# A two-layer attention and mixture-of-experts kernel: rows turned back in the slot of their put, one shared unit's matmuls moved, register loads split

## What was changed

The transposes that turn results back move from the slot after the put, where they stood behind gate and up, to the end of the slot of the put, and their wait on `y_put` goes up by two. ScalarE's copy of turned rows moves from between the two puts to the start of the next slot. Gate and up of the last shared unit move behind the matmuls of the token list and of the step rows. The registers of pairs 20 to 31 are loaded by VectorE and ScalarE in two parts of six pairs each, by VectorE at the start of slots 22 and 28.

```diff
--- before.py
+++ after.py
@@ -377,7 +377,7 @@
 
         def turned_back_in(slot):
 
-            pair = slot - 4 - SHARED
+            pair = slot - 3 - SHARED
             return range(twos_final(pair - 1), twos_final(pair)) if 0 <= pair < PAIRS else range(0)
 
         GU, DN, XT, YT, HT = (4, 5), (6, 7), (2, 3), (2, 3), (0, 1)
@@ -391,6 +391,7 @@
         LAST_SLOT = UNITS + 4
 
         MOST = 20
+        LATER = range(MOST, PAIRS, (PAIRS - MOST) // 2)
 
         def halves_of(u):
 
@@ -636,7 +637,7 @@
                 mm.then_inc(xt_done, 1)
 
             def turn_back(b, slot):
-                pe.wait_ge(y_put, 2 * (slot - 3 - SHARED))
+                pe.wait_ge(y_put, 2 * (slot - 2 - SHARED))
                 if b >= 2:
                     pe.wait_ge(y_odd if b % 2 else y_even, b // 2)
                 for i in range(2):
@@ -765,10 +766,10 @@
             rank_mm(1)
             starts_mm()
             shared_gate_up_mm(2)
+            token_list_mm()
+            step_rows_mm()
             pe.wait_ge(r_dve, 6)
             shared_gate_up_mm(3)
-            token_list_mm()
-            step_rows_mm()
 
             experts_of = {}
 
@@ -793,8 +794,6 @@
                     pe.wait_ge(wlo_ready, E)
                 if SHARED <= s < UNITS:
                     gate_up_mm(s, experts_of[pair])
-                for b in turned_back_in(s):
-                    turn_back(b, s)
                 for b in turned_in(s):
                     turn_rows(b)
                 if SHARED <= s - 1 < UNITS:
@@ -803,6 +802,8 @@
                     shared_down_mm(DOWN_IN[s])
                 if SHARED <= s - 2 < UNITS:
                     down_mm(s - 2, experts_of[s - 2 - SHARED])
+                for b in turned_back_in(s):
+                    turn_back(b, s)
 
 
 
@@ -1130,8 +1131,6 @@
                 pair = u - SHARED
                 if pair == 0:
                     dve.wait_ge(pad_ready, 1)
-                if pair == MOST:
-                    load_first_rows(MOST, PAIRS - MOST)
                 dve.wait_ge(xt_ready, twos_needed(pair))
                 if u >= SHARED + 2:
                     dve.wait_ge(gu_done, u - 1)
@@ -1215,6 +1214,9 @@
 
             for s in range(LAST_SLOT):
                 early = s <= LATE + 2
+                for first in LATER:
+                    if s == first + 2:
+                        load_first_rows(first, LATER.step)
                 if early:
                     for b in turned_in(s - 1):
                         low_rows(b)
@@ -1522,8 +1524,12 @@
             step_values(MOST - 4, 4)
             for s in range(LAST_SLOT):
                 done = s - 3 - SHARED
-                if done == MOST:
-                    step_values(MOST, PAIRS - MOST)
+                for first in LATER:
+                    if done == first:
+                        step_values(first, LATER.step)
+                for b in turned_back_in(s - 1):
+                    if b % 2:
+                        take_back(b)
                 for b in turned_in(s - 1):
                     high_rows(b)
                 if SHARED < s <= UNITS:
@@ -1532,9 +1538,6 @@
                     silu(s)
                 if 0 <= done < PAIRS:
                     put(s - 3, 0, rows_of[done][0])
-                for b in turned_back_in(s):
-                    if b % 2:
-                        take_back(b)
                 if 0 <= done < PAIRS:
                     put(s - 3, 1, rows_of[done][1])
             load_ln_exp()
```

## The computation

```python
def _clamped_swiglu(x, wg, wu, wd):
    g = jnp.clip(x @ wg.T, -ALPHA, ALPHA)
    u = jnp.clip(x @ wu.T, -ALPHA, ALPHA)
    return jax.nn.silu(g) * u @ wd.T
...
logits = flat @ router_w.T
scores = jnp.sqrt(jax.nn.softplus(logits))
_, idx = jax.lax.top_k(scores + expert_bias, K)          # K = 4 of E = 32
topv = jnp.take_along_axis(scores, idx, axis=1)
topv = topv / (topv.sum(axis=-1, keepdims=True) + 1e-20)
...
def body(acc, xs):
    wg, wu, wd, p = xs
    return (acc + p[:, None] * _clamped_swiglu(flat, wg, wu, wd), None)
out, _ = jax.lax.scan(body, jnp.zeros_like(flat), (gate_w, up_w, down_w, probs.T))
out = out + _clamped_swiglu(flat, shared_gate_w, shared_up_w, shared_down_w)
```

## Baseline

| | before |
|---|---|
| median of 3 runs | 247.15 us (246.21 to 248.19) |
| the profiled execution | 246.04 us, span 244.2 us |
| TensorE matmul busy | 195.9 us (80% of the span) |
| VectorE busy | 186.5 us (76%) |
| ScalarE busy | 139.8 us (57%) |
| GpSimd busy | 70.3 us (29%) |
| mean granted TensorE clock | 0.935 of full speed |

### Profiler output for the unedited kernel

How to read it: one execution, slowest core, us unless ns; L and a number is a source line. 1 busy time by engine, 2 the same in 40 slices (tenths; PEclk the granted TensorE clock), 3 DMA queues, 4 the chain that set the end, 5 groups by cost and what they waited for, 6 DMA issues and landing times.

```text
span 244.2 us, 5093 instructions
## 1 busy us (share of the span) xinstructions
PE 195.9 (80%) x1504; PEld 154.0 (63%) x1504; DVE 186.5 (76%) x506; ACT 139.8 (57%) x337; POOL 70.3 (29%) x77
## 2 busy tenths in 40 slices
PE   0399987698998597984789999999799998662950
PEld 0235433577996385763678999888788896541630
DVE  2889988889998869987688989976878775300894
ACT  2779996956886432331146776754465556602573
POOL 0000000050000000047777786000665766650000
PEclk9999999799999769599999999999999999987696
DMA  6895679433468200003333331000131222128933
GB/s 178 332 389 169 224 219 311 131 118 120 141 190 269 89 16 0 0 24 100 102 105 105 110 109 46 1 4 3 64 111 56 97 96 103 67 107 270 349 111 129
DMA packets 17016, 31.54 MB, mean 129 GB/s; under 512 B 2528, under 2 KB 10080, under 8 KB 16992
## 3 DMA queue, kind: packets, MB, share of 16 engines
q1 hardware_dynamic: 13920, 22.84, 28.5%
q0 software_dynamic: 3072, 8.39, 10.8%
HBM read 24.93 MB, written 6.29 MB: 128 GB/s over the span
## 4 chain that ended last, share of the span: by engine, by line
PE 43%; DVE 24%; ACT 12%; issue 7%; DMA 6%; POOL 6%; POOLq 0%; ACTq 0%; DVEq 0%; SPq 0%
PE bank L523 25%; DVE w_lo L848 5%; ACT w_hi L1331 3%; DVE front L1266 3%; PE bank L693 3%; PE bank L658 3%; PE bank L593 3%; POOL choice_rows L500 2%; PE bank L644 2%; POOL logit_work L475 2%; PE bank L634 2%; DMA w_hi<-choice_rows 2%; POOL cst L475 2%; PE bank L579 1%; DMA front<-in_x 1%
## 5 line engine op out<-in xcount | busy, mean ns | idle before, releaser
L1148 DVE TENSOR_SCALAR rings<-bank 128x512 f32<-128x512 f32 x36 | 24.7, 688 | 8.5 <-PE bank L523 8.1
L1493 ACT ACTIVATE rings<-bank 128x256 f16<-128x256 f32 x32 | 12.3, 383 | 31.3 <-PE bank L693 31.3
L1498 ACT ACTIVATE middle<-bank 128x256 f32 x64 | 24.4, 381 | 4.8 <-ACT middle L1498 4.7
L523 PE MATMUL bank<-rings,w_hi 128*128 128x128 f16 x256 | 26.1, 220 | 0.1
L523 PE MATMUL bank<-w_hi,oh 128*128 x128 | 23.7, 273 | 2.4 <-DVE rings L1148 1.6
L500 POOL DMA_INDIRECT choice_rows<-logit_work,home x16 | 16.0, 997 | 29.6 <-DVE logit_work L1176 25.9
L523 PE MATMUL bank<-rings,w_lo 128*128 128x128 f16 x128 | 23.8, 219 | 0.0
L523 PE MATMUL bank<-w_hi,logit_work 128*128 x128 | 23.6, 273 | 0.0
L475 POOL DMA_INDIRECT logit_work<-x_rows,token x16 | 16.2, 1010 | 24.8 <-DVE token L1104 20.2
L848 DVE SCALAR_TENSOR_TENSOR w_lo<-front,w_hi 128x768 f16<-128x768 f32 x24 | 22.2, 947 | 0.7 <-ACT w_hi L1331 0.6
L523 PEld LDWEIGHTS bank<-rings,w_hi 128*128 x256 | 20.0, 98 | 2.0 <-issue 0.9
(11 more groups left out here) (194 smaller groups left out, 511.0 us busy)
## 6 DMA issues: line engine op xcount, KB each, us to landing
front<-in_experts SPq DMA_DIRECT2D x24, 384.0 KB, 3.5
w_hi<-choice_rows SPq DMA_DIRECT2D x8, 512.0 KB, 7.6
logit_work<-in_experts SPq DMA_DIRECT2D x8, 384.0 KB, 3.9
front<-in_x SPq DMA_DIRECT2D x2, 512.0 KB, 4.6
x_rows<-z_sb SPq DMA_DIRECT2D x8, 128.0 KB, 2.8
out<-front SPq DMA_DIRECT2D x8, 128.0 KB, 1.7
cst<-in_consts SPq DMA_DIRECT2D x1, 740.5 KB, 7.6
middle<-in_expand SPq DMA_DIRECT2D x1, 576.0 KB, 4.9
```

Of the source, the lines that this page charges most:

```text
L523: mm = pe.matmul(dst, lefts[c][a_], rights[c][b_], start=(c == 0 and a_ + b_ == 0), stop=(c == n - 1 and a_ == 1))
L1148: dve.tensor_scalar(gu[:, u % 2, :], source[:, :], most, -most, ALU.min, ALU.max).then_inc(clipped, 1)
L1493: act.activation(hTs[:, u % 3, 0, :], bank[HT[u % 2]][:, 0:2 * P], ACT.Copy).then_inc(hth_ready, 1)
L1498: act.activation(yd[:, :, bass.ds(row, W)], bank[DN[u % 2]][:, i * DC * W:(i + 1) * DC * W].rearrange("p (c n) -> p c n", c=DC), ACT.Copy, ...
```

## Expected

The prediction took TensorE to bound the kernel where the change acts, at 2.64 us a slot. From 247.15 us, plus 17.4 of stalls, less 1.5 for loads and 1.0 at the end, it forecast 262 us, range 256 to 268.

## Timing with the edit

Slower: a run takes 7.3% more time than it did.

The changed kernel takes 264.24 us (median of 4 runs, 263.38 to 266.22), the kernel before, run beside it, 246.68 us (246.2 to 248.19): a ratio of 1.0733 with a 95% interval of 1.0695 to 1.077, or +17.6 us. The profiled execution has a span of 262.6 us, 18.4 us more than before.

What follows compares the result with a forecast made beforehand.

Steps and rivals of the forecast that it cites:

- main term: In slots that turn back, TensorE waits for ScalarE's puts behind same-slot silu: period 3.98 us, +17.4 us in all.
- The count of stalls: Sixteen sets are turned back, 13 of them in slots that still have gate and up: 13 x 1.34 us.
- The gift of 1.5 us from the split loads: TensorE's stall of 1.56 us behind VectorE's register load would be given back, about 1.5 us.
- a lower clock: With the longer idle stretches, a lower clock could add to the forecast sum; no size given.
- The moved shared unit: Gate and up of the last shared unit, moved, would fill idle TensorE time; counted as nothing.
- The tail: At the end, the copy at 207.47 and the last eight scatters should come about 1 us earlier.
- The stall itself: Per slot, TensorE has 0.88 us of other work in a 2.22 us chain, so it stalls 1.34 us.

## Review

### Why the prediction held in its main term, and where it failed

**The main cause, as forecast: a wait that hangs on the same slot's work.** A slot is one round of the engines' loops. With turning back at the end of the slot, TensorE waits for two puts that ScalarE does only behind silu, which needs the clip, which needs gate and up of this same slot. Turning back starts 2.22 us after gate and up end (171.04 to 173.26 us in the changed kernel's trace), while TensorE has only about 0.88 us of other work. The prediction read the same 2.22 us in the trace of before, where the slots run out and no further work hides the chain. The period became 4.03 us, forecast 3.98. The difference is that four transposes after a stall take 0.49 us until the next matmul starts and not 0.44. With turning back alone moved the kernel took 260.41 us, 14.0 more than before. With the whole change, but the puts at the start of ScalarE's slot, it took 243.98 us: 20.3 below the change, with nothing altered on TensorE. TensorE's idle time ahead of turning back was 2.2 us before, 16.5 us in the change and 1.3 us with the puts first. So what costs is that the puts stand behind silu of the same slot, and not the place of turning back in itself.

**How such a wait shows.** In the profile page of the changed kernel turning back has only 10.5 us of busy time for its 64 transposes; its cost stands as 16.5 us of idle time before it, put down to ScalarE's puts. The Trainium skill's page "Perfetto Trace Analysis", section "The 4-stage abstract model", sets the wait for semaphores apart from the execution of an instruction; the trace agrees.

**The count of stalls was one too high.** The prediction took 13 sets that are turned back in slots with gate and up, 13 x 1.34 = 17.4 us. But a stall costs time only if gate and up of a further slot stand behind it. The set turned back in slot 35, the last slot with gate and up, has none behind it, and there the kernel before waited for the same puts. Twelve slots are left, and each is 1.39 us longer (4.03 instead of 2.64): 12 x 1.39 = 16.7 us.

**Small waits of before were not taken off.** The prediction added its stalls to slots that had waits of their own. Slots 22 to 35 of before already held 3.4 us above their floor of 2.64 us (2.20 without turning back), 1.8 of them in slot 24. The stalls swallowed these.

**The gift of 1.5 us from the split loads did not come.** The prediction read TensorE's 1.56 us of idle time before 172.29 us as a wait for VectorE's load of 24 registers; the profile names VectorE as the releaser. But TensorE loads 24 registers of its own at the start of the same slot, and what it needed of VectorE was ready at 170.57 us, before it fell idle at 170.73. With VectorE's and ScalarE's loads split in two and nothing else changed, VectorE's clip came 1.4 us earlier, TensorE stood still for 1.57 us all the same, and the kernel took 246.02 us against 246.43, no difference. In the change this load falls behind the stall, where it costs 1.53 us, and the lower clock that followed made gate and up 1.42 us longer. With TensorE's load put ahead of its wait in the changed kernel the time fell by 2.9 us, to 261.32 us. The prediction said that a lower clock could add to its sum; it did so in one of the twelve slots.

**The moved shared unit was counted as nothing and cost 2.4 us.** The prediction had gate and up of the last shared unit, moved behind the token list's matmuls, fill idle time of TensorE. Before, they ran at 101 to 104 us, while TensorE waited for VectorE to finish the list's operand at 103.7. Moved, they run at 107.0 to 110.8 us at a granted clock of 0.50 (0.61 before), and VectorE's clip of them waits 1.91 us, ahead of all that the slots need of VectorE. What they left behind in the changed kernel was an idle stretch of 2.84 us. The edit alone took 248.81 us against 246.43. In the changed kernel the slots start 2.91 us later, with this edit alone 2.50 (at slot 9). The difference need not come from the other edits: in the two kernels that alter the change only inside the slots (TensorE's load ahead of its wait, the puts first) they start 2.30 and 2.47 us later at slot 9. One profiled execution of each is kept, so the cause of this spread stays open.

**The tail was right.** The tail is what follows the last gate and up. The copy of the set of pair 28 and with it the last eight scatters come earlier by 1.03 us, counted from the last gate and up; the prediction took off 1.0.

**The sum.** Between slot 21 and slot 35: 16.7 of stalls, 2.9 in slot 24 (1.5 of load and 1.4 of clock), 0.4 in two other slots, less 3.4 of waits that were there before, is 16.6 us. With 2.9 at the head and 1.0 off in the tail it makes the 18.4 us of the span, within rounding. The prediction had 17.4 - 1.5 - 1.0 = 14.9. It was 7.7 us too low in some terms (2.9 at the head, 2.9 for load and clock in slot 24, 0.4 in two other slots, 1.5 for the gift that never came) and 4.1 us too high in others (0.7 for the overcounted stall, 3.4 for the swallowed waits). The stall itself, 1.34 us forecast and 1.39 measured, was understood; that the other errors largely cancelled, and 262 us missed 264.24 by only 2.2, is luck. The three edits alone add up to 14.0 + 2.4 - 0.4 = 16.0 of the 17.6 us, the last of them not clear of noise. Most of the rest stands in slot 24, where the clock dropped, as it did not with turning back alone moved (2.74 us for gate and up against 1.50).

### What to carry to other kernels

When a wait is raised from the last round's count to this round's, write out what the producer does in its own order before it signals: if anything there depends on this round's work of the waiting engine, the engines stop overlapping and the loop's period becomes the length of the chain. Here it was enough to put the producer's independent work (the puts) ahead of its dependent work (silu). And before a stall is credited to the engine that the profile names, look for register loads of the stalled engine itself, since these show only as "issue" or hide behind the named one.

### What the runs showed of the hardware

- A load of 24 registers took TensorE 1.53 us, some 64 ns each. Put ahead of the wait for the puts, which had left TensorE idle for 1.18 us, most of it went: the chain shows 0.39 us of it.
- TensorE's clock fell in slot 24 of the changed kernel and not in the kernel with turning back alone, where much the same load and stall stood before it (1.44 us of "issue"); the eleven other stalls of the changed kernel left it at its upper level (1.00 at 168 to 177 and at 182.5 to 223 us). So in the one profiled execution kept of each kernel, the stalls alone do not tell whether it falls; whether it falls there in every execution is not shown. At the lower level the 256-column matmuls start 0.21 us apart, 0.11 at the upper. The Trainium skill's page "TensorE: Matmul & The Clock Gate", Part 1, has the distance as columns divided by 1.2 GHz at the lower state, which for 256 columns is an estimate of 0.213 us; by that the trace agrees.
